# Row operands laid out by the host, later weight folds, and four reordered products in a two-layer graph kernel

## The chip, the cores and the metric

The kernel runs on one core of a Trainium2 chip, as one program with one launch. The metric is the device time of one execution in microseconds (us). The engines have queues of their own and meet only through semaphores: TensorE (PE; its weight loads are shown as PEld) multiplies into eight PSUM banks of 128x512 float32, VectorE (DVE) and ScalarE (ACT) work on tiles and read PSUM, GpSimd (POOL) does small things, and SyncE (SP) issues the transfers.

## The reference

Two layers work on x, 256 tokens of 512 numbers, and 4352 edges between tokens. All arithmetic is float32.

```python
# layer one
xn = ln(x)
adj = zeros(256, 256).at[src, dst].add(1)
x = x + adj @ (xn @ W.T + b) / adj.sum(-1) + linear_attention(xn, W_qkv, random_matrix, W_out, b_out)
h = ln(x); s = softmax(h @ Wg + bg); e = argmax(s)          # 8 experts, one each
x = x + (relu(h @ W1[e] + b1[e]) @ W2[e] + b2[e]) * s[e]
# layer two
xn = ln(x)
x = x + segment_sum((xn @ weight)[src] * edge_weight, dst) + bias + random_feature_attention(xn, w_qkv, w_feat, w_proj)
xn = ln(x); h = ln(xn) * ln1_g + ln1_b
p = softmax(h @ Wr @ codebook.T / 0.7); top 2 of 64 experts, weights w
hmoe = sum over the top 2 of w * (silu(h @ W1[e] + b1[e]) @ W2[e] + b2[e]) + 0.25 * (silu(h @ Ws1 + bs1) @ Ws2 + bs2)
x = x + xn + hmoe + silu((ln(hmoe) * ffln_g + ffln_b) @ Wf1 + bf1) @ Wf2 + bf2
```

## The kernel before, in words

Every float32 operand of a matmul is cut in two parts of a shorter format: ScalarE rounds it to `hi` (`high`, `high_block`), VectorE takes the rest, `lo` = value - `hi` (`low`, `low_block`, `low_half` for half a block). A product is then three matmuls: hi*hi, hi*lo, lo*hi (`mm3`). `grouped` issues those that need no late `lo` first (`early`) and the others last (`after_low`). `turn` transposes a tile of 128 tokens by four matmuls with the identity into PSUM. The tokens are two such tiles, numbered 0 and 1.

The order of all work is written out by hand, per engine. The stages:

1. **Edges** (pass j of 34, `edges(j)`, L496 and L497). VectorE and ScalarE build the one-hot matrices of 128 edges in one of eight buffers; TensorE accumulates the adjacency matrix of both layers from them, four matmuls a pass. Between the passes other work of layer one is woven in, at the passes that the constants at the file's head give: the input's norm `ln0` and its transposes (`TURN_AT`), `fold` (L509: random_matrix multiplied into a 128x512 piece of the query or key weights, eight folds, at `FOLD_AT`), queries, keys (`key` needs the rest of the last fold, `fold_lo`), values, the graph's projection.
2. **Layer one's mixing.** Linear attention gives z for both tiles; then `aggregate` (adjacency times projection, L429 to L431, banks 0 and 1), the transposes of z, `row_sum` (biases by a matmul with a 35-row operand, L604, from rows that `rows0` brings), and the output product of each tile (weights block `OUT0`, banks 2 and 3). VectorE adds: `mixed0` is graph product over degree plus x, `x1` is that plus the output product (L1405). Then norm `ln1` (statistics, a power on GpSimd, `normalize`, L1216), its transpose, three matmuls that fill (`keep_clock`, L464), and the gate's logits (L704).
3. **Layer one's experts.** One product for all experts (weights `UP0`), a gate on VectorE, transposes of the shares (L721) and of the hidden units `h0`, the bias by the shares (`expert_bias`, L738, with operands `cT`, `b2`), the product with `DOWN0`; VectorE makes x2 (L1512) and norm `ln2`.
4. **Layer two's mixing**, with blocks `GNN1`, `K1`, `Q1`, `V1`, `PROJ1`, up to x3 (L1636) and the double norm `ln4` (L1647).
5. **Layer two's experts.** `router` (r), a second small product `lg1` (L888), choice of two on VectorE (`select`), exponentials on ScalarE (L1144), `comb`, its transpose and `spread_halves` (L1423 to L1427), which the loop over experts waits for (`comb1_16`). The loop takes eight laps of products that keep TensorE busy; then sums, norm and the last small network.

Weights come as 1 MB blocks (`stream`) in four buffers on SP's queue, in order; a load waits for VectorE's `raw_used`, the cut of the block that was in its buffer.

The parts that the change touches hang together so: in stage 2 VectorE's queue is `low_half(OUT0, 1)` (L1236), the rests of z, `mixed0` of both tiles, `low_block(UP0)` (L1229), then for each tile x1, statistics, norm; behind that the gate of tile 0, the rest of b2 (`low("b2_0")`), `low_block(DOWN0)`, the gate's weights and the shares' rest (L1221 on `v_hi`). ScalarE cuts b2 after the first turned tile of `ln1`. TensorE in stage 5 (before):

```python
early(bank[2][:, :], units[0][0:2], "a")
turn("ln4", 1, True)
...
early(bank[2][:, :], units[0][2:4], "a", False)
after_low(bank[2][:, :], units[0], "a", "ln4_lo", 1).then_inc(sem("units0"), 1)
```

Of the kernel before, what the change touches and what calls it, by code (L numbers as in the profile page):

```python
# [15 lines left out]
P = 128  # L16
T = 256
# [26 lines left out]
TURN_AT, QUERY_AT, KEY_AT, VALUE_AT = 6, 12, 14, 16  # L44
FOLD_AT = (0, 1, 4, 5, 7, 8, 9, 10)
# [47 lines left out]
def raw_count(r):  # L93
# [43 lines left out]
    "turned": NORMS, "hi": tuple(c for c in CUTS if c[0] != "ln4"), "lo": CUTS,  # L137
# [41 lines left out]
def gnn_kernel(nc, x, edges, stream, cols, small, bg, rows0, rows1, codebook, b2_0, b2_1, wf2, out):  # L179
    with ExitStack() as ctx:  # L180
# [76 lines left out]
        b2_hi, b2_lo = v_hi[0:P, 0:D], v_lo[0:E1 + 1, 0:D]  # L257
        cT_hi, cT_lo = v_hi[0:P, D:D + T], v_lo[0:E1 + 1, D:D + T]
# [46 lines left out]
        def _(sp):  # L305
# [25 lines left out]
            sp.wait_ge(sem("cleared"), 1)  # L331
            for a in (0, REST_ROW):
                sp.dma_start(rows[a:a + UNIT_ROW + 1, ROW_V1, :], rows0).then_inc(sem("rows0_in"), 16)
            load(2)
            sp.wait_ge(sem("cleared"), 2)
            for a in (0, 32, 64):
                sp.dma_start(b2s[a:a + E0, :], b2_0).then_inc(sem("b2_0_in"), 16)
# [88 lines left out]
        def _(pe):  # L426
# [174 lines left out]
            aggregate("agg0_done", 0, 1)  # L601
# [8 lines left out]
            for tt in range(NT):  # L610
                pe.wait_ge(sem("z_hi"), nth("z_hi", tt + 1))
                grouped(bank[2 + tt][:, :], token_parts(v_hi, v_lo, OUT0, tt), "a", "z_lo", tt + 1, False)\
                    .then_inc(sem("o_done"), 1)
# [96 lines left out]
            turn("ln1", 0)  # L710
            keep_clock(3, 0, adj_hi[:, 0, :])
# [52 lines left out]
            pe.wait_ge(sem("ln2_hi"), nth("ln2_hi", 1))  # L764
            early(bank[0][:, :], first, "a")
            turn("ln2", 1)
            after_low(bank[0][:, :], first, "a", "ln2_lo", 1).then_inc(sem("s_done"), 1)
            pe.wait_ge(sem("ln2_hi"), nth("ln2_hi", 2))
# [93 lines left out]
            def router():  # L862
# [3 lines left out]
                grouped(bank[4][0:E1, 0:T], parts, "b", "ln4_lo", 2).then_inc(sem("r_done"), 1)  # L866
# [24 lines left out]
            after_low(bank[3][:, :], units[1], "a", "ln4_lo", 2).then_inc(sem("units0"), 1)  # L891
# [72 lines left out]
        def _(act):  # L964
# [50 lines left out]
            for j in range(ET):  # L1015
# [7 lines left out]
                if j in (8, 9):  # L1023
                    high_turned("ln0", xT_hi, j - 8)
# [16 lines left out]
                if j == 30:  # L1041
                    high("rows", wide_hi[0:STACK, 1024:1024 + D], rows[0:STACK, ROW_V1, :], "rows0_in", 32)
# [44 lines left out]
            for tt in range(NT):  # L1087
                high_turned("ln2", xT_hi, tt)
# [111 lines left out]
        def _(dve):  # L1200
# [52 lines left out]
            dve.memset(rows[0:64, ROW_V1, :], 0.0).then_inc(sem("cleared"), 1)  # L1253
            dve.memset(b2s[:, :], 0.0).then_inc(sem("cleared"), 1)
# [43 lines left out]
            for j in range(ET):  # L1298
# [512 lines left out]
```

## Time and profile before

| | before |
|---|---|
| median of three runs | 266.75 us (266.21 to 266.92) |
| the profiled execution | 266.39 us, of it 264.6 in the span of the profile |
| TensorE busy | 256.6 us, 97% of the span |
| VectorE busy | 209.6 us, 79% |
| ScalarE busy | 136.7 us, 52% |
| GpSimd busy | 17.2 us, 7% |
| mean granted TensorE clock | 0.999 |
| transfers in the second and third of 40 slices | 396 and 395 GB/s |
| chain that ended last, shares | PE 88%, DVE 6%, DMA 2%, issue 1%, ACT 1% |

All times are from the span's start. Busy time of TensorE says where it was occupied, and not that it ran at its peak: matmuls are pipelined, so one of 512 columns lasts 0.39 us and the next starts 0.23 after it. What an instruction costs the engine is therefore read from start to start. The same holds, less so, for VectorE and ScalarE. "L12" is line 12 of the kernel; a helper's line stands for all that call it, so a line is told apart by its tile's name. A bracket at the end of a row is the engine's idle time ahead of it and what ended it.

### The profile page before, as it was taken

What the parts mean: (1) busy time and instruction counts of PE and PEld (TensorE: products, weight loads), DVE (VectorE), ACT (ScalarE), POOL (GpSimd) and SP (SyncE); (2) the same over time, 40 slices, a digit from 0 to 9 for tenths busy, and PEclk for the clock granted to TensorE, in tenths of its full rate; (3) what the DMA queues carried; (4) which work ended last, traced back from release to release, by engine and by line L of the source; (5) the groups of instructions that cost most, each with busy time, mean ns of one, the idle gap of its engine ahead of it and who ended that gap; (6) DMA issues with size and microseconds to landing.
All of it is one profiled execution on the core that took longest, in us unless ns stands there. A gap on an engine that the chain in (4) does not pass through costs nothing.

```text
span 264.6 us, 4310 instructions
## 1 busy us (share of the span) xinstructions
PE 256.6 (97%) x1571; PEld 223.7 (85%) x1571; DVE 209.6 (79%) x403; ACT 136.7 (52%) x210; POOL 17.2 (7%) x29
## 2 busy tenths in 40 slices
PE   6999999999999999999989999999999999999994
PEld 5999988887776799998878989989898898989872
DVE  7889799899899699868788899996676868684053
ACT  6478745767444347685155975434554544442031
POOL 3100000000100037000030000000000000000020
PEclk9999999999999999999999999999999999999999
DMA  5997331004434259504402645875364640000002
GB/s 123 396 395 258 135 118 43 2 0 159 160 120 140 99 192 306 179 2 159 159 0 74 246 151 206 290 308 168 152 239 156 235 159 0 0 0 0 2 0 81
DMA packets 7664, 37.12 MB, mean 140 GB/s; under 512 B 1601, under 2 KB 1857, under 8 KB 3681
## 3 DMA queue, kind: packets, MB, share of 16 engines
q1 hardware_dynamic: 7504, 36.89, 39.4%
q8 instruction: 9, 0.15, 0.2%
q10 hardware_dynamic: 144, 0.03, 0.1%
q14 instruction: 7, 0.05, 0.1%
HBM read 36.40 MB, written 0.52 MB: 140 GB/s over the span
## 4 chain that ended last, share of the span: by engine, by line
PE 88%; DVE 6%; DMA 2%; issue 1%; ACT 1%; SPq 0%; DVEq 0%; ACTq 0%
PE bank L429 21%; PE bank L430 20%; PE bank L431 20%; PE bank L497 6%; PE bank L447 3%; PE bank L496 3%; PE bank L436 3%; PE bank L509 3%; PE bank L438 3%; DMA raw<-stream 2%; PE bank L472 2%; DVE w_lo L1229 1%; PE bank L932 1%; PE bank L944 1%; DVE bnst L1204 1%
## 5 line engine op out<-in xcount | busy, mean ns | idle before, releaser
L1229 DVE TENSOR_TENSOR w_lo<-raw,w_hi 128x2048 fp32r<-128x2048 f32 x29 | 66.1, 2287 | 12.3 <-ACT w_hi L977 12.3
L977 ACT ACTIVATE w_hi<-raw 128x2048 fp32r<-128x2048 f32 x30 | 57.2, 1915 | 18.9 <-PE bank L431 18.9
L429 PE MATMUL bank<-xT_hi,w_hi 128*128 128x256 f32 x176 | 50.5, 287 | 0.0
L430 PE MATMUL bank<-xT_lo,w_hi 128*128 128x256 f32 x176 | 49.6, 282 | 0.0
L431 PE MATMUL bank<-xT_hi,w_lo 128*128 128x256 f32 x176 | 49.6, 282 | 0.0
L429 PEld LDWEIGHTS bank<-xT_hi,w_hi 128*128 128x128 f32 x176 | 33.6, 191 | 0.8 <-DVE w_lo L1229 0.3
L430 PEld LDWEIGHTS bank<-xT_lo,w_hi 128*128 128x128 f32 x176 | 33.6, 191 | 0.4
L431 PEld LDWEIGHTS bank<-xT_hi,w_lo 128*128 128x128 f32 x176 | 33.6, 191 | 0.0
L429 PE MATMUL bank<-w_hi,wide_hi 128*128 128x512 f32 x80 | 31.9, 398 | 0.0
L1078 ACT ACTIVATE fa<-bank,colsb 128x256 f32<-128x256 f32 x40 | 16.7, 476 | 29.2 <-PE bank L431 29.2
L431 PE MATMUL bank<-w_hi,wide_lo 128*128 128x512 f32 x80 | 31.6, 395 | 0.0
L430 PE MATMUL bank<-w_lo,wide_hi 128*128 128x512 f32 x80 | 31.6, 395 | 0.0
L431 PEld LDWEIGHTS bank<-w_hi,wide_lo 128*128 128x128 f32 x80 | 15.0, 188 | 3.7
L429 PEld LDWEIGHTS bank<-w_hi,wide_hi 128*128 128x128 f32 x80 | 15.1, 188 | 3.1
L430 PEld LDWEIGHTS bank<-w_lo,wide_hi 128*128 128x128 f32 x80 | 15.0, 188 | 3.1
L1489 DVE TENSOR_TENSOR fb<-fa,bank 128x512 f32<-128x512 f32 x16 | 11.0, 685 | 8.3 <-ACT fa L1078 8.3
L379 POOL TENSOR_TENSOR rstd<-ve,mhalf 128x1 f32<-128x1 f32 x10 | 6.4, 649 | 83.4 <-DVE ve L1211 83.4
L1506 DVE TENSOR_TENSOR wide_lo<-fb,wide_hi 128x512 fp32r<-128x512 f32 x16 | 11.1, 693 | 0.6
L436 PE MATMUL bank<-w_hi,xT_hi 128*128 128x512 f32 x24 | 9.9, 411 | 0.4 <-ACT xT_hi L986 0.2
L429 PE MATMUL bank<-w_hi,xT_hi 128*128 128x512 f32 x24 | 9.5, 396 | 0.0
L438 PE MATMUL bank<-w_lo,xT_hi 128*128 128x512 f32 x24 | 9.4, 393 | 0.0
L431 PE MATMUL bank<-w_hi,xT_lo 128*128 128x512 f32 x24 | 9.4, 392 | 0.0
(340 smaller groups left out, 545.4 us busy)
## 6 DMA issues: line engine op xcount, KB each, us to landing
raw<-stream SPq DMA_DIRECT2D x31, 1024.0 KB, 4.8
raw<-stream SPq DMA_DIRECT2D x8, 256.0 KB, 6.0
xs<-x SPq DMA_DIRECT2D x2, 256.0 KB, 5.3
rows<-rows SPq DMA_DIRECT2D x1, 512.0 KB, 6.5
rows<-rows SPq DMA_DIRECT2D x1, 256.0 KB, 5.5
out<-xs SPq DMA_DIRECT2D x1, 256.0 KB, 2.0
out<-xs SPq DMA_DIRECT2D x2, 128.0 KB, 2.4
b2s<-b SPq DMA_DIRECT2D x1, 128.0 KB, 8.7
```

Of the source, the lines that this page charges most:

```text
L429: pe.matmul(o, a_hi, b_hi, start=first, stop=False)
L430: pe.matmul(o, a_hi, b_lo, start=False, stop=False)
L431: return pe.matmul(o, a_lo, b_hi, start=False, stop=last)
L436: pe.matmul(o, a_hi, b_hi, start=(first and k == 0), stop=False)
L438: pe.matmul(o, a_hi, b_lo, start=False, stop=False)
L447: ins = pe.matmul(o, x, y, start=False, stop=(k == len(parts) - 1))
L497: ins = pe.matmul(bank[h][:, :], lhs, hot[:, T:3 * T], start=(j == 0), stop=(j == ET - 1))
L977: act.activation(w_hi[i % SLOTS][:, :], raw[:, r % RAWS, :], ACT.Copy).then_inc(sem("hi_cut"), 1)
L1078: act.activation(fa[:, j * 512 + mm * T:j * 512 + (mm + 1) * T], bank[(2 if g else 6) + j][:, mm * T:(mm + 1) * T], func, bias=bias).then_ ...
L1229: dve.tensor_tensor(w_lo[i % SLOTS][:, :], raw[:, raw_index(i) % RAWS, :], f32(w_hi[i % SLOTS][:, :]), ALU.subtract).then_inc(sem("raw_use ...
L1489: dve.tensor_tensor(fb[:, a].rearrange("p (m t) -> p m t", m=2), fa[:, a].rearrange("p (m t) -> p m t", m=2), bank[6 + g % 2][:, 0:T].unsq ...
L1506: dve.tensor_tensor(wide_lo[:, o], fb[:, a], f32(wide_hi[:, o]), ALU.subtract)\
```

## The change: what it does

1. `TURN_AT` goes from pass 6 to 7 and `FOLD_AT` from passes 0, 1, 4, 5, 7 to 10 to passes 4 to 11. VectorE's statistics, norm and rests of the input, and ScalarE's cuts of it, move by one pass with them.
2. `rows0` (35 rows) and `b2_0` (96 rows) are laid out with their zeros by the host: one transfer each in place of two and three, with no wait for clears, and the two clears on VectorE go.
3. `b2` and `cT` lie in the buffers of the key and query features instead of the values', so that ScalarE cuts b2 between the turned z and the cut of `DOWN0`. VectorE takes its rest behind tile 0's `ln1` norm.
4. TensorE's graph product of tile 1 moves from before the row sums to between the output products of the two tiles; the transpose of `ln1` tile 0 moves into tile 1's output product, between its first eight and last four matmuls; `keep_clock` goes. VectorE's `mixed0` of tile 1 and the two halves of the `UP0` cut move to places around tile 0's x1.
5. `ln2`'s tile 0 is cut by ScalarE in two halves, and TensorE starts on each as it comes.
6. The second half of `early` for tile 0 goes ahead of the second `ln4` transpose. The router's `lo` matmuls go behind tile 1's eight early ones, and the second small product behind that tile's last four.

```diff
-TURN_AT, QUERY_AT, KEY_AT, VALUE_AT = 6, 12, 14, 16
-FOLD_AT = (0, 1, 4, 5, 7, 8, 9, 10)
+TURN_AT, QUERY_AT, KEY_AT, VALUE_AT = 7, 12, 14, 16
+FOLD_AT = tuple(range(4, 12))
...
-        b2_hi, b2_lo = v_hi[0:P, 0:D], v_lo[0:E1 + 1, 0:D]
-        cT_hi, cT_lo = v_hi[0:P, D:D + T], v_lo[0:E1 + 1, D:D + T]
+        b2_hi, b2_lo = kf_hi[:, 0:D], kf_lo[0:E1 + 1, 0:D]
+        cT_hi, cT_lo = qf_hi[:, 0:T], qf_lo[0:E1 + 1, 0:T]
...
-            sp.wait_ge(sem("cleared"), 1)
-            for a in (0, REST_ROW):
-                sp.dma_start(rows[a:a + UNIT_ROW + 1, ROW_V1, :], rows0).then_inc(sem("rows0_in"), 16)
+            sp.dma_start(rows[0:STACK, ROW_V1, :], rows0).then_inc(sem("rows0_in"), 16)
             load(2)
-            sp.wait_ge(sem("cleared"), 2)
-            for a in (0, 32, 64):
-                sp.dma_start(b2s[a:a + E0, :], b2_0).then_inc(sem("b2_0_in"), 16)
+            sp.dma_start(b2s[:, :], b2_0).then_inc(sem("b2_0_in"), 16)
...
             for tt in range(NT):
                 turn("z", tt)
-            aggregate("agg0_done", 0, 1)
...
-            for tt in range(NT):
-                pe.wait_ge(sem("z_hi"), nth("z_hi", tt + 1))
-                grouped(bank[2 + tt][:, :], token_parts(v_hi, v_lo, OUT0, tt), "a", "z_lo", tt + 1, False)\
-                    .then_inc(sem("o_done"), 1)
+            mixes = [token_parts(v_hi, v_lo, OUT0, tt) for tt in range(NT)]
+            pe.wait_ge(sem("z_hi"), nth("z_hi", 1))
+            grouped(bank[2][:, :], mixes[0], "a", "z_lo", 1, False).then_inc(sem("o_done"), 1)
+            aggregate("agg0_done", 0, 1)
+            pe.wait_ge(sem("z_hi"), nth("z_hi", 2))
+            early(bank[3][:, :], mixes[1], "a", False)
+            turn("ln1", 0)
+            after_low(bank[3][:, :], mixes[1], "a", "z_lo", 2).then_inc(sem("o_done"), 1)
...
             row_sum(bank[2], 1)
-            turn("ln1", 0)
-            keep_clock(3, 0, adj_hi[:, 0, :])
             logits0(0)
...
-            pe.wait_ge(sem("ln2_hi"), nth("ln2_hi", 1))
-            early(bank[0][:, :], first, "a")
+            for h in range(2):
+                pe.wait_ge(sem("ln2_hi"), nth("ln2_hi", h + 1))
+                early(bank[0][:, :], first[2 * h:2 * h + 2], "a", h == 0)
...
             early(bank[2][:, :], units[0][0:2], "a")
-            turn("ln4", 1, True)
             pe.wait_ge(sem("ln4_hi_act"), 4)
             early(bank[2][:, :], units[0][2:4], "a", False)
+            turn("ln4", 1, True)
             after_low(bank[2][:, :], units[0], "a", "ln4_lo", 1).then_inc(sem("units0"), 1)
...
-            router()
+            router(False)
             early(bank[3][:, :], units[1], "a")
+            router(True)
+            after_low(bank[3][:, :], units[1], "a", "ln4_lo", 2).then_inc(sem("units0"), 1)
...
             ins.then_inc(sem("lg1_done"), 1)
-            after_low(bank[3][:, :], units[1], "a", "ln4_lo", 2).then_inc(sem("units0"), 1)
...
             for tt in range(NT):
                 high_turned("z", v_hi, tt)
+            act.wait_ge(sem("kv_done"), nth("kv_done", 1))
+            high("b2_0", b2_hi[0:96, :], b2s[0:96, :], "b2_0_in", 16)
             high_block(4)
...
                 if tt == 0:
-                    act.wait_ge(sem("o_done"), nth("o_done", 2))
-                    high("b2_0", b2_hi[0:96, :], b2s[0:96, :], "b2_0_in", 48)
                     high_block(6)
...
-            for tt in range(NT):
-                high_turned("ln2", xT_hi, tt)
+            for h in range(2):
+                high("ln2", tile_of(xT_hi, 0)[:, 2 * h:2 * h + 2, :], tile_of_bank(6)[:, 2 * h:2 * h + 2, :], "ln2_turned", 1)
+            high_turned("ln2", xT_hi, 1)
...
-            dve.memset(rows[0:64, ROW_V1, :], 0.0).then_inc(sem("cleared"), 1)
-            dve.memset(b2s[:, :], 0.0).then_inc(sem("cleared"), 1)
...
-                if j in (4, 5):
-                    stats("ln0", x_tiles[j - 4], j - 4, f"x{j - 4}_in", 16)
-                if j in (6, 7):
-                    normalize("ln0", x_tiles[j - 6], j - 6, xn_tiles[j - 6])
-                if j in (10, 11):
-                    low_turned("ln0", xT_lo, xT_hi, j - 10)
+                if j in (5, 6):
+                    stats("ln0", x_tiles[j - 5], j - 5, f"x{j - 5}_in", 16)
+                if j in (7, 8):
+                    normalize("ln0", x_tiles[j - 7], j - 7, xn_tiles[j - 7])
+                if j in (11, 12):
+                    low_turned("ln0", xT_lo, xT_hi, j - 11)
...
-            low_block(3)
...
+            mixed0(0)
+            low_half(UP0, 0)
             for tt in range(NT):
                 dve.wait_ge(sem("o_done"), nth("o_done", tt + 1))
                 dve.wait_ge(sem("mixed0"), tt + 1)
                 dve.tensor_tensor(xs[:, tt, :], bank[2 + tt][:, :], base[:, tt, :], ALU.add).then_inc(sem("x1"), 1)
                 stats("ln1", x_tiles[tt], tt, "x1", tt + 1)
-                if tt == 1:
+                if tt == 0:
+                    mixed0(1)
+                else:
                     low_ln1(0)
                 normalize("ln1", x_tiles[tt], tt, xn_tiles[tt])
+                if tt == 0:
+                    low_half(UP0, 1)
+                    low("b2_0", b2_hi[32:64, :], b2s[32:64, :], b2_hi[32:64, :])
...
             gate_pick(0)
-            low("b2_0", b2_hi[32:64, :], b2s[32:64, :], b2_hi[32:64, :])
             low_block(4)
```

## Rows read from the trace of the kernel before

**Rows 1.** Waits of TensorE: engine, line, awaited; us in total, times, longest

```profile
PE bank L447 <- DVE wide_lo L1221: 0.5, 1, 0.5
PE bank L436 <- ACT xT_hi L986: 0.2, 1, 0.2
```

**Rows 2.** Timeline of the first 28 us: start, length, engine, line, tiles, shape

```profile
1.69 3.44 PE L550 MATMUL bank<-ident 128*128 128x128 f32 x16 [1.69 <-POOL ident L372]
...
5.55 0.28 PE L499 MATMUL bank<-adj_hi 128*128 128x256 f32 x1
...
6.31 0.49 ACT L1021 ACTIVATE static_lo<-static_lo,ew_lo 128x256 fp32r<-128x256 f32 x1
...
6.66 1.08 PE L509 MATMUL bank<-small_raw,raw 128*128 128x64 f32 x8 [0.83 <-DMA raw<-stream]
...
15.65 0.60 PE L472 MATMUL bank<-ident,xn 128*128 128x128 f32 x4
...
16.44 0.59 ACT L986 ACTIVATE xT_hi<-bank 128x512 fp32r<-128x512 f32 x1
...
17.94 0.69 DVE L1221 TENSOR_TENSOR wide_lo<-bank,wide_hi 128x512 fp32r<-128x512 f32 x1 [0.19 <-ACT wide_hi L986]
...
26.13 0.68 DVE L1221 TENSOR_TENSOR wide_lo<-bank,wide_hi 128x512 fp32r<-128x512 f32 x1
...
27.32 0.28 PE L429 MATMUL bank<-wide_hi,xT_hi 128*128 128x256 f32 x1
```

**Rows 3.** Timeline at edge pass 32: its one-hot's last step, its first matmul

```profile
50.03 0.50 ACT L1018 ACTIVATE adj_hi<-adj_hi,ew_hi 128x256 fp32r<-128x256 f32 x1
...
51.04 0.28 PE L496 MATMUL bank<-adj_hi 128*128 128x256 f32 x1
```

**Rows 4.** Timeline from layer one's output products to the expert bias

```profile
59.77 1.21 DVE L1236 TENSOR_TENSOR w_lo<-raw,w_hi 128x1024 fp32r<-128x1024 f32 x1
...
62.10 0.73 PE L604 MATMUL bank<-wide_hi 35*128 35x512 f32 x2
...
62.76 0.50 PE L436 MATMUL bank<-w_hi,v_hi 128*128 128x512 f32 x1
...
65.84 0.69 DVE L1405 TENSOR_TENSOR xs<-bank,base 128x512 f32<-128x512 f32 x1
...
68.40 0.55 DVE L1216 TENSOR_SCALAR xn<-xs,mv,rstd 128x512 f32<-128x512 f32 x1 [0.73 <-POOL rstd L379]
...
68.86 0.68 DVE L1405 TENSOR_TENSOR xs<-bank,base 128x512 f32<-128x512 f32 x1
...
70.34 1.06 PE L704 MATMUL bank<-small_raw,fb 128*128 128x8 f32 x8
...
73.57 2.29 DVE L1229 TENSOR_TENSOR w_lo<-raw,w_hi 128x2048 fp32r<-128x2048 f32 x1
...
79.11 0.29 DVE L1221 TENSOR_TENSOR v_hi<-bank,v_hi 32x128 fp32r<-32x128 f32 x1
...
79.55 0.47 PE L738 MATMUL bank<-v_hi 96*128 96x512 f32 x1
```

**Rows 5.** Timeline at the second transpose of layer two's first norm

```profile
89.60 0.55 DVE L1216 TENSOR_SCALAR xn<-xs,mv,rstd 128x512 f32<-128x512 f32 x1
...
90.21 0.65 PE L472 MATMUL bank<-ident,xn 128*128 128x128 f32 x4
```

**Rows 6.** Timeline from the second ln4 transpose to the loop over experts

```profile
136.74 0.66 PE L472 MATMUL bank<-ident,xn 128*128 128x128 f32 x4 [0.60 <-DVE xn L1647]
...
144.97 0.28 ACT L1144 ACTIVATE wk<-top,wk 128x2 f32<-128x2 f32 x1
...
155.48 0.43 DVE L1427 SCALAR_TENSOR_TENSOR iota<-bank,iota 64x256 f16<-64x256 f32 x1
...
156.43 0.27 PE L429 MATMUL bank<-xT_hi,w_hi 128*128 128x256 f32 x1
```

**Rows 7.** One stretch: us, busy PE, PEld, DVE, ACT, POOL, granted clock, transfers

```profile
134.00:138.00 4.00, 3.25 (x20) 2.50 (x20) 3.75 (x11) 2.77 (x8) 2.14 (x3) 1.00 0.00 0
```

More of the change, by code:

```diff
@@ L136 @@
     "bn": LN, "mv": LN, "var": LN, "rstd": LN, "xn": NORMS,
-    "turned": NORMS, "hi": tuple(c for c in CUTS if c[0] != "ln4"), "lo": CUTS,
+    "turned": NORMS, "hi": tuple((c[0], 3) if c[0] == "ln2" else c for c in CUTS if c[0] != "ln4"), "lo": CUTS,
     "f": (("q", 1), ("k", 1), ("kv", 2), ("k1", 2), ("q1", 2), ("v1", 2)),
@@ L763, in _ @@
             first = token_parts(xT_hi, xT_lo, GNN1, 0)
-            pe.wait_ge(sem("ln2_hi"), nth("ln2_hi", 1))
-            early(bank[0][:, :], first, "a")
+            for h in range(2):
+                pe.wait_ge(sem("ln2_hi"), nth("ln2_hi", h + 1))
+                early(bank[0][:, :], first[2 * h:2 * h + 2], "a", h == 0)
             turn("ln2", 1)
             after_low(bank[0][:, :], first, "a", "ln2_lo", 1).then_inc(sem("s_done"), 1)
-            pe.wait_ge(sem("ln2_hi"), nth("ln2_hi", 2))
+            pe.wait_ge(sem("ln2_hi"), nth("ln2_hi", 3))
             pe.wait_ge(sem("x2"), 2)
@@ L859, in _, with router @@
             grouped(bank[3][:, :], token_parts(v_hi, v_lo, PROJ1, 1), "a", "y1_lo", 2).then_inc(sem("p1_done"), 1)
-            def router():
+            def router(rest):
                 parts = [(st_hi[:, ST_RF + kt * E1:ST_RF + (kt + 1) * E1], st_lo[:, ST_RF + kt * E1:ST_RF + (kt + 1) * E1],
                           xT_hi[:, kt * T:(kt + 1) * T], xT_lo[:, kt * T:(kt + 1) * T]) for kt in range(KT)]
-                grouped(bank[4][0:E1, 0:T], parts, "b", "ln4_lo", 2).then_inc(sem("r_done"), 1)
+                if rest:
+                    after_low(bank[4][0:E1, 0:T], parts, "b", "ln4_lo", 2).then_inc(sem("r_done"), 1)
+                else:
+                    early(bank[4][0:E1, 0:T], parts, "b")
             units = [token_parts(xT_hi, xT_lo, FFN1, tt) for tt in range(NT)]
@@ L1022, in _ @@
                 ins.then_inc(sem("hot_w"), 1)
-                if j in (8, 9):
-                    high_turned("ln0", xT_hi, j - 8)
+                if j in (9, 10):
+                    high_turned("ln0", xT_hi, j - 9)
                 if j in (10, 11, 13, 15):
@@ L1041, in _ @@
                 if j == 30:
-                    high("rows", wide_hi[0:STACK, 1024:1024 + D], rows[0:STACK, ROW_V1, :], "rows0_in", 32)
+                    high("rows", wide_hi[0:STACK, 1024:1024 + D], rows[0:STACK, ROW_V1, :], "rows0_in", 16)
                 if j == 31:
@@ L1392, in _, with mixed0 @@
             dve.wait_ge(sem("degr"), 1)
-            for tt in range(NT):
+            def mixed0(tt):
                 dve.wait_ge(sem("agg0_done"), nth("agg0_done", tt + 1))
@@ L1406, in _ @@
                 stats("ln1", x_tiles[tt], tt, "x1", tt + 1)
-                if tt == 1:
+                if tt == 0:
+                    mixed0(1)
+                else:
                     low_ln1(0)
                 normalize("ln1", x_tiles[tt], tt, xn_tiles[tt])
+                if tt == 0:
+                    low_half(UP0, 1)
+                    low("b2_0", b2_hi[32:64, :], b2s[32:64, :], b2_hi[32:64, :])
             def select(n, tt, k):
@@ L1516, in _ @@
                 else:
-                    low_turned("ln2", xT_lo, xT_hi, 0)
+                    low("ln2", tile_of(xT_lo, 0), tile_of_bank(6), tile_of(xT_hi, 0), 2)
                 normalize("ln2", x_tiles[tt], tt, xn_tiles[tt])
-            low_turned("ln2", xT_lo, xT_hi, 1)
+            low("ln2", tile_of(xT_lo, 1), tile_of_bank(7), tile_of(xT_hi, 1), 3)
             low_block(6)
@@ L1780 @@
     cols = np.zeros((P, COLS), np.float32)
-    rows0 = np.zeros((UNIT_ROW + 1, D), np.float32)
-    rows0[0], rows0[1], rows0[UNIT_ROW] = w["L0_gnn_b"], w["L0_mix_b_out"], w["L0_ffn_b1"].reshape(E0 * DFF)
+    rows0, b2_0 = np.zeros((STACK, D), np.float32), np.zeros((96, D), np.float32)
+    for a in (0, REST_ROW):
+        rows0[a], rows0[a + 1], rows0[a + UNIT_ROW] = w["L0_gnn_b"], w["L0_mix_b_out"], w["L0_ffn_b1"].reshape(E0 * DFF)
+    for a in (0, 32, 64):
+        b2_0[a:a + E0] = w["L0_ffn_b2"]
     b1 = np.concatenate([interleaved(b[:, :, None]) for b in w["L1_ffn_b1"].reshape(-1, D // DFF, DFF)])
@@ L1799 @@
                            w["L1_ffn_bf2"]]),
-        "codebook": w["L1_ffn_codebook"].T, "b2_0": w["L0_ffn_b2"], "b2_1": w["L1_ffn_b2"],
+        "codebook": w["L1_ffn_codebook"].T, "b2_0": b2_0, "b2_1": w["L1_ffn_b2"],
         "wf2": w["L1_ffn_Wf2"],
```

## The prediction

> **What bounds the kernel now.** I read the waits of TensorE first, then the timeline around each of them. TensorE is busy nearly all the time (the table above), so there is little to win: the view of waits names five places where a matmul waited over 0.1 us, and the first lies before any real work. Of the other four two are short, 0.5 and 0.2 us, around layer one's last product and the norm after it [rows 1]; the longer two, a fold behind its weights and a transpose behind the second norm ahead of layer two's experts, are shown below where they lie. So about 2 us of TensorE idling can be attacked, and from about 156 us to the end (the loop over experts and the tail) there is nothing among these waits. The question at each place is who is late next. For that I follow VectorE, which runs without a break for long stretches behind TensorE, and ask whether it can follow when TensorE is early.
>
> **Start: turn and folds later.** Edge pass 0 issues its last matmul at 5.55 and could be followed 0.12 later (that is the pitch of a 128x256 matmul); the fold waits until 6.66 [rows 2]. The gap is 0.99 us. In the new order passes 1 to 3 stand there. TensorE, at 0.70 a pass, asks for their one-hots at 5.67, 6.37 and 7.07; the last of pass 3 is done at 6.80 [rows 2], those of 1 and 2 before it, so the gap closes whole. From there the order is passes of 0.70 and folds of 0.90 as before, so TensorE comes to the queries about one us early, waiting for nothing.
>
> VectorE doesn't gain as much. The second transpose of the input ended at 16.25 [rows 2]; by the same count it starts at 15.38 and ends at 15.98. ScalarE then cuts this tile and the first fold, 0.59 each, to 17.15, and VectorE's rest of the first fold can start there instead of at 17.94. But the rest of the second tile, which lay ahead of it, now lies behind (0.60). From 17.94 to the last fold's rest at 26.13 VectorE ran 8.19 us; so that rest starts at 17.15 + 8.19 + 0.60 = 25.94, only 0.2 earlier, and ends at 26.62. The keys need it; TensorE reaches them at 26.27 and waits until 26.67, where before they began at 27.32. **Gain 0.65.** After that the one-hots must not be late: ScalarE finished that of pass 32 at 50.53 and TensorE used it at 51.04 [rows 3]. With TensorE 0.65 and ScalarE 0.2 earlier, 0.06 of these 0.51 are left. It just fits, so I take 0.65; the bounds are 0.2 (all follows VectorE) and 0.99 (VectorE's order costs nothing).
>
> **Operands laid out by the host.** Two clears on VectorE go, but it waited for the edges' transfer right after them, so nothing is won. SP issues two transfers in place of five, and doesn't wait for the clears. They carry 0.2 MB more, 0.5 us at the 396 GB/s of the table. Ahead of the first folds nothing changes in SP's queue; behind these two come the stream's blocks, whose first reader is the cut in pass 12, 18 us into the span, and their own readers are in pass 30 and later. I take 0; late by the whole 0.5 they would still be early.
>
> **Graph product between the output products** (times of before's clock). Now the two row sums come right after the transposes of z, and with them the wait for the output weights' second half, which VectorE ends at 60.98 [rows 4]. Before, the graph product of tile 1 covered that; now TensorE, free at 60.63, waits 0.40, to 61.03. The row sums take 0.66 (62.10 to 62.76 before), tile 0's output product 2.88 (twelve matmuls of 0.24), so it runs 61.69 to 64.57, and VectorE's sum x1, which came 3.08 after its start, comes at 64.77 instead of 65.84. The first half of the UP0 cut (1.21, by the row of the same half-cut) is done by then.
>
> Then TensorE: graph product 1.45, to 66.0; eight of tile 1's twelve, to 67.9. VectorE: x1 to the norm 2.56, so 67.33, and 0.60 to the transpose, 67.93. These meet, so the three filler matmuls have no gap to fill. Transpose 0.44, last four matmuls 1.0: tile 1's product ends at 69.37 where it ended at 68.4, and its x1 can start at 69.55. On VectorE, behind the norm's 0.46, stand the half cut (1.15 by start to start) and the rest of b2 (0.60 by start to start, as any of 512 columns), also to 69.55. Before it was 68.86: **0.69 later**. From there to the cut of the DOWN0 weights took 4.71 us. Of it the rest of b2 goes (0.60), and 0.2 of waiting for ScalarE's copy of the turned tile. So the cut starts at 69.55 + 4.71 - 0.80 = 73.46 instead of 73.57.
>
> That cut is what counts. From 73.57 VectorE runs in order, without a free stretch over 0.2, to the shares' rest at 79.11 to 79.40, which releases the expert bias at 79.55 [rows 4]. TensorE comes to the gate logits at 69.65 instead of 70.34, 0.69 early, and gives it back by there: it waits 0.2 at the second ln1 transpose, and 0.2 each at the first of h0 and at this bias. **Gain 0.10**; bounds: a gain of 0.69 (logits to logits), a loss of 0.69 (x1 late and nothing given back). ScalarE's cut of b2 moves to a stretch where it idled before the next turned tile; uncovered it would cost 0.6, by the cuts of 512 columns. The load that waits for UP0's whole cut goes out some 3 us later, and its block is cut 13 us after that.
>
> **Layer two's norm by halves.** The matmuls wait 0.2 for ScalarE [rows 1]; half a tile comes sooner. But the transpose of tile 1 then follows at 90.21, when its norm (89.60 to 90.15) is done [rows 5]. TensorE arrived exactly then; now it arrives 0.2 early and waits. **Gain 0**, at most 0.22; the extra ScalarE instruction costs at most 0.28 (the smallest ScalarE instruction of [rows 6]), while VectorE, its next reader, is still in the other tile's statistics.
>
> **Router's rest behind.** The other four matmuls of tile 0's first half fill the 0.60 wait [rows 6]: the transpose goes at 136.93 instead of 136.74, the matmuls behind it 0.73 early. The turned tile, 0.2 later, holds up the router's first products by 0.15, so TensorE is 0.58 ahead at 144. But the second logits now stand behind a rest of 0.95, and end 0.48 later; VectorE's selection with them. ScalarE's exponentials, behind a copy that comes 0.45 earlier, take up most: the second one (144.97 before) waits for the selection, to 145.05. So all of VectorE behind it is 0.08 late, and the spread weights (155.48, to 155.91) are there at 156.05 with the semaphore. TensorE would enter the loop at 155.85 and waits; before it entered at 156.43 [rows 6]. **Gain 0.38**; bounds 0.58 (no wait) and 0 (the 0.48 passed on in full: 156.45).
>
> **Sum.** 0.65 + 0.10 + 0 + 0.38 = 1.13 us. The profiled execution took 266.39 (span 264.6 and 1.8 around it), so 265.26; against the median of the runs, 266.75, it makes **265.6**. The loop and the tail have no wait that an earlier start would meet.
>
> **Rivals.**
> *All of it is kept.* VectorE's chains don't bind: 0.99 + 0.69 + 0.22 + 0.58 = 2.5, 264.3. For it: TensorE is 97% busy and sets the chain of waits nearly everywhere. Against it: [rows 2, 4] show VectorE's last result within 0.2 us of TensorE's need. Chance 0.10.
>
> *Swallowed.* The start follows VectorE (0.2), the second x1's delay isn't quite given back, the later logits are passed on: 0 to 0.5 gained, about 266.5. For it: 0.06 of room at pass 32, and two chains of VectorE of equal length at 69.55. Chance 0.27.
>
> *The clock falls (slower).* The fillers are gone, and TensorE has new waits at 61.0 (0.40) and after. At half clock (1.2 of 2.4 GHz) a stretch t costs t/2: over 2.3 us of it eat the gain. If it lasted as long as the warm-up at the start, 3.44 us for 16 passes [rows 2], each fall would cost 1.7: 267.3 after one, 269.0 after two. Against it: from 134 to 138 TensorE was busy 3.25 of 4 us and its granted clock stayed 1.00 [rows 7]; no new wait is as long as that one. The Trainium skill (TensorE: Matmul & The Clock Gate, Part 1: The HAM clock gate) says the clock goes to half when the engine has been idle, so fillers are worth keeping; by that rule the sum would have such a fall added, by the row none. Chance 0.05.
>
> **How the numbers follow.** Forecast 0.58, rivals 0.10, 0.27 and 0.05. A measurement of this kernel tells 0.3% (0.8 us) from no change. Of the forecast 0.08 ends short of that; the swallowed case all does. One fall of the clock is within it, two are not; I count 0.01 and 0.04. Faster 0.60, same 0.36, slower 0.04. The range leaves out most of the first rival and the falls: 264.7 to 266.6, which holds the forecast's own 265.1 to 266.1.
>
> **What would show it.** No wait before the first fold; a short one of 0.4 at the keys; one at the row sums; the expert bias held by the shares' rest, the second ln2 transpose by its norm, the loop's entry by the spread weights. Wrong would be: one-hots late near pass 32, the x1 of tile 1 more than 0.7 us behind where the start's shift puts the old one, or a granted clock under 1.00 before 250.

## The result, and the profile after

The changed kernel took **267.68 us** (median of five runs, 267.39 to 267.91), the kernel before 266.73 beside it (266.21 to 266.92): a ratio of 1.0043, 95% interval 1.0033 to 1.0054. The forecast of 265.6, a gain, was wrong: it is a loss of about 1 us, 0.9 to 1.4 by the interval. The profiled execution took 267.41 with a span of 265.4.

The waits of TensorE in the trace after, the answer to [rows 1] (what it waited for; us in total, times, longest):

```profile
PE bank L468 <- DVE xn L1220: 1.7, 2, 1.4
PE bank L546 <- POOL ident L368: 1.7, 1, 1.7
PE bank L443 <- DVE wide_lo L1225: 0.5, 1, 0.5
PE bank L600 <- DVE w_lo L1240: 0.2, 1, 0.2
```

The two old waits, for the fold's weights and ahead of the second ln4 transpose, are gone. In their place TensorE waits 1.7 us for layer one's two norms, 1.4 of it for the first. The wait at the row sums (L600) had been forecast; the view counts 0.2 of idle time in it, from start to start it is 0.40.

The timeline after, at the places of [rows 2 to 6]:

```profile
5.90 0.63 PE L493 MATMUL bank<-adj_hi 128*128 128x512 f32 x1
6.33 0.41 PE L495 MATMUL bank<-adj_hi 128*128 128x256 f32 x1
...
9.50 1.00 PE L505 MATMUL bank<-small_raw,raw 128*128 128x64 f32 x8
...
16.32 0.60 PE L468 MATMUL bank<-ident,xn 128*128 128x128 f32 x4
...
27.53 0.38 PE L425 MATMUL bank<-wide_hi,xT_hi 128*128 128x256 f32 x1
...
51.34 0.36 PE L492 MATMUL bank<-adj_hi 128*128 128x256 f32 x1
...
53.31 0.40 PE L493 MATMUL bank<-adj_lo 128*128 128x512 f32 x1
...
64.04 1.09 PE L443 MATMUL bank<-w_hi,v_lo 128*128 128x512 f32 x4
...
66.12 0.39 PE L427 MATMUL bank<-proj_hi,adj_lo 128*128 128x512 f32 x1
...
66.55 0.69 DVE L1409 TENSOR_TENSOR xs<-bank,base 128x512 f32<-128x512 f32 x1 [2.06 <-PE bank L427]
...
69.71 0.66 PE L468 MATMUL bank<-ident,xn 128*128 128x128 f32 x4 [1.36 <-DVE xn L1220]
...
71.53 0.69 DVE L1409 TENSOR_TENSOR xs<-bank,base 128x512 f32<-128x512 f32 x1
...
73.28 0.69 DVE L1225 TENSOR_TENSOR xT_lo<-fb,xT_hi 128x512 fp32r<-128x512 f32 x1
...
73.44 0.95 POOL L375 TENSOR_TENSOR rstd<-ve,mhalf 128x1 f32<-128x1 f32 x1 [4.37 <-DVE ve L1215]
...
74.42 0.55 DVE L1220 TENSOR_SCALAR xn<-xs,mv,rstd 128x512 f32<-128x512 f32 x1 [0.44 <-POOL rstd L375]
...
75.68 2.28 DVE L1233 TENSOR_TENSOR w_lo<-raw,w_hi 128x2048 fp32r<-128x2048 f32 x1
...
81.65 0.47 PE L736 MATMUL bank<-kf_hi,qf_hi 96*128 96x512 f32 x1
...
92.30 0.66 PE L468 MATMUL bank<-ident,xn 128*128 128x128 f32 x4
...
158.19 0.38 PE L425 MATMUL bank<-xT_hi,w_hi 128*128 128x256 f32 x1 [0.22 <-issue]
```

Rows of the kernel before that the readings need beside [rows 2 to 6]:

```profile
52.92 0.40 PE L497 MATMUL bank<-adj_lo 128*128 128x512 f32 x1
...
70.76 0.55 POOL L379 TENSOR_TENSOR rstd<-ve,mhalf 128x1 f32<-128x1 f32 x1 [2.39 <-DVE ve L1211]
...
70.88 0.69 DVE L1221 TENSOR_TENSOR xT_lo<-fb,xT_hi 128x512 fp32r<-128x512 f32 x1 [0.20 <-ACT xT_hi L986]
...
88.86 0.68 DVE L1221 TENSOR_TENSOR xT_lo<-bank,xT_hi 128x512 fp32r<-128x512 f32 x1
...
89.02 0.55 POOL L379 TENSOR_TENSOR rstd<-ve,mhalf 128x1 f32<-128x1 f32 x1 [3.10 <-DVE ve L1211]
```

Three things are to be seen. At the start the first edge passes run slowly: 0.43 from one matmul to the next at 5.90, where 512 columns take 0.23 later. The keys come at 27.53, later than before. In the middle, x1 of tile 0 (66.55) starts when the last aggregate matmul (66.12) is done, and not when its own product is (the last four matmuls from 64.04, so the last starts at 64.74). VectorE idled 2.06 for it, and its row names that aggregate (L427) as what it waited for. And GpSimd's second reciprocal root (the power in the norm, L375) takes 0.95; in the kernel before, at the same place (70.76), it took 0.55.

The end hides another thing. From the start of the last matmul to the end of the span it took 4.16 us before (260.41 to 264.57) and 3.10 after (262.33 to 265.43), with the same instructions in it. That matmul and the transfers from 260.0 to the span's end, first of the kernel before (a row of a queue gives packets, MB and share; the row of `out` the median time to landing):

```profile
260.41 0.38 PE L944 MATMUL bank<-wf2s,fb 128*128 128x256 f32 x1
...
q14 instruction: 1, 0.01, 0.6%
...
out<-xs SPq DMA_DIRECT2D x2, 128.0 KB, 2.4
```

and the kernel after, from 262.0 to the span's end, where the row of queue 14 is missing:

```profile
262.33 0.38 PE L947 MATMUL bank<-wf2s,fb 128*128 128x256 f32 x1
...
q1 hardware_dynamic: 432, 0.52, 43.8%
...
out<-xs SPq DMA_DIRECT2D x2, 128.0 KB, 1.9
```

Before, an 8 KB packet of instructions went through the transfer engines at 262.77, ahead of the output's last packet. Of the output's 48 completions (counts on a semaphore) 47 had come by 263.11; the last came at 264.18. After, all 48 came by 265.03, 0.01 after the one before it, and the instructions' packet followed at 266.53, past the span's end. So the loss ahead of the end is larger than the total tells: a gain of 1.06 at the end stands against it.

### The profile page after: what moved, and what is told of

Read it like the earlier page. It is cut to its first block, busy times and chain, and to the rows that moved or that the text cites. A ratio compares the mean times of both kernels' runs of the same rounds, so it can differ in the third digit from the quotient of the medians.

```text
span 265.4 us, 4301 instructions
## 1 busy us (share of the span) xinstructions
PE 257.8 (97%) x1568; PEld 223.9 (84%) x1568; DVE 208.5 (79%) x402; ACT 136.8 (52%) x211; POOL 17.7 (7%) x29
## 4 chain that ended last, share of the span: by engine, by line
PE 84%; DVE 11%; issue 2%; ACT 1%; POOL 1%; DVEq 0%; POOLq 0%
PE bank L425 20%; PE bank L426 20%; PE bank L427 20%; PE bank L493 5%; PE bank L443 3%; PE bank L432 3%; PE bank L492 3%; PE bank L434 2%; DVE w_lo L1233 2%; DVE wide_lo L1225 1%; PE bank L546 1%; PE bank L505 1%; PE bank L468 1%; DVE w_lo L1240 1%; PE bank L935 1%
## 5 line engine op out<-in xcount | busy, mean ns | idle before, releaser
L1233 DVE TENSOR_TENSOR w_lo<-raw,w_hi 128x2048 fp32r<-128x2048 f32 x28 | 63.8, 2286 | 12.3 <-ACT w_hi L980 12.3
L427 PE MATMUL bank<-xT_hi,w_lo 128*128 128x256 f32 x176 | 49.6, 282 | 0.0
L427 PEld LDWEIGHTS bank<-xT_hi,w_lo 128*128 128x128 f32 x176 | 33.6, 191 | 0.0
L427 PE MATMUL bank<-w_hi,wide_lo 128*128 128x512 f32 x80 | 31.6, 396 | 0.0
L427 PEld LDWEIGHTS bank<-w_hi,wide_lo 128*128 128x128 f32 x80 | 15.0, 188 | 3.7
L375 POOL TENSOR_TENSOR rstd<-ve,mhalf 128x1 f32<-128x1 f32 x10 | 6.9, 702 | 84.5 <-DVE ve L1215 84.5
L427 PE MATMUL bank<-w_hi,xT_lo 128*128 128x512 f32 x24 | 9.4, 392 | 0.0
```

The costliest lines, as they stand in the source:

```text
L427: return pe.matmul(o, a_lo, b_hi, start=False, stop=last)
L1233: dve.tensor_tensor(w_lo[i % SLOTS][:, :], raw[:, raw_index(i) % RAWS, :], f32(w_hi[i % SLOTS][:, :]), ALU.subtract).then_inc(sem("raw_use ...
```

## The experiments

Theory: x1 of tile 0 waits for the wrong product. The products of the aggregate and of the output are counted on one semaphore, as the table SERIES["done"] says. The wait for the first output product is for a number of counts that assumes both aggregates ahead of it. With the second aggregate issued behind it, the number is reached one product too late. (By the same table the wait of tile 1's `mixed0` for its aggregate is reached one product too early, by the first output product. It does no harm only because VectorE comes to it behind x1 of tile 0; elsewhere such a count would let wrong data be read.) The rivals: VectorE's order is itself too long, or the start loses the time. Each timed run below (five rounds) is compared with the kernel before on its own chip, where that took 266.16 to 266.21. The bracket behind a ratio is its 95% interval.

**Own count.**

```diff
-             ("agg0", 2), ("o", 2),
+             ("o", 2),
```

> The changed kernel with one edit: the aggregate products of layer one count on a semaphore of their own, so that the wait for the first output product ends with that product and not with the aggregate product of tile 1 that is now issued behind it. Theory (shared count): VectorE's x1 of tile 0 starts within 0.4 us of the last matmul of its output product (in the changed kernel 1.4 us later, at the end of the aggregate product), the 1.5 us wait of TensorE ahead of the first ln1 transpose shrinks under 0.3, and the time falls by 1.2 to 1.6 us, from 267.7 to about 266.3. Rival (VectorE's order is the limit): x1 comes early, but the half cut, the rest of b2 and GpSimd's reciprocal root that takes 0.95 beside VectorE hold the second tile, and less than 0.6 comes back: 267.1 or more. Rival (the loss is the start's): no change, 267.6.

Measured: 265.87, ratio 0.9986 (0.9974 to 0.9998). Its timeline:

```profile
52.67 0.40 PE L493 MATMUL bank<-adj_lo 128*128 128x512 f32 x1
...
64.54 0.69 DVE L1409 TENSOR_TENSOR xs<-bank,base 128x512 f32<-128x512 f32 x1 [0.68 <-PE bank L443]
...
67.70 0.66 PE L468 MATMUL bank<-ident,xn 128*128 128x128 f32 x4
...
71.27 0.69 DVE L1225 TENSOR_TENSOR xT_lo<-fb,xT_hi 128x512 fp32r<-128x512 f32 x1
...
71.43 0.94 POOL L375 TENSOR_TENSOR rstd<-ve,mhalf 128x1 f32<-128x1 f32 x1 [4.36 <-DVE ve L1215]
...
72.41 0.55 DVE L1220 TENSOR_SCALAR xn<-xs,mv,rstd 128x512 f32<-128x512 f32 x1 [0.44 <-POOL rstd L375]
...
90.29 0.66 PE L468 MATMUL bank<-ident,xn 128*128 128x128 f32 x4
```

x1 now follows the output product (L443, the last of which starts at 64.11) by 0.43, and the transpose has no wait. Between the ratio of the changed kernel and this one lie 1.5 us; between the two traces, from the last edge matmul to the second ln2 transpose, 1.37 (38.99 and 37.62). The shared count is shown, and it is the largest loss.

**The graph product's part undone.** (the old order of these products, with fillers, ScalarE's cut of b2 and VectorE's cuts where they were)

```diff
             for tt in range(NT):
                 turn("z", tt)
-
+            aggregate("agg0_done", 0, 1)
...
-            grouped(bank[2][:, :], mixes[0], "a", "z_lo", 1, False).then_inc(sem("o_done"), 1)
-            aggregate("agg0_done", 0, 1)
...
             mixed0(0)
-            low_half(UP0, 0)
+            mixed0(1)
+            low_block(3)
...
```

> The changed kernel with the graph product and the output products of layer one put back in their old order (with the fillers, ScalarE's cut of b2 behind the output products and VectorE's old order of the cuts there); the new start, the halves and the router's new order stay. Theory (the loss lies in this part, by the shared count): x1 of tile 1 comes 2.2 to 2.7 us after that of tile 0 as before, the expert bias 2.1 us earlier than in the changed kernel less what the start adds, and the time is 1.5 to 1.9 us under the changed kernel's: 265.8 to 266.2. Rival (the loss is the start's later clock): it stays within 0.4 us of the changed kernel, 267.3 or more.

Measured: 265.08, ratio 0.9962 (0.9947 to 0.9976). This is under what the theory gave, and a gain of 1.0 us on the kernel before, though in the next two runs the start and the router alone give none. Something else in the change gains about a microsecond; the end of the span was the place to look. Against the changed kernel the ratios give 2.2 us, give or take 0.5, the traces 1.70 (38.99 and 37.29); the chance of the start, below, is in the ratios and not in that stretch of the traces.

**Start alone, and router alone.** (each put into the kernel before)

```diff
-TURN_AT, QUERY_AT, KEY_AT, VALUE_AT = 6, 12, 14, 16
-FOLD_AT = (0, 1, 4, 5, 7, 8, 9, 10)
+TURN_AT, QUERY_AT, KEY_AT, VALUE_AT = 7, 12, 14, 16
+FOLD_AT = tuple(range(4, 12))
...
```

> The kernel before with the new order of the start alone (transposes of the input one pass later, the folds behind passes 4 to 11, the steps of VectorE and ScalarE moved with them). My step: the gap ahead of the first fold closes and 0.2 to 0.65 us is gained, 266.1 to 266.5. Rival (the gap was hidden by the half clock): in the changed kernel the full clock began 2.3 us later than in the kernel before, the passes that fill the gap run at half speed, and the keys come 0.2 us later than before: 266.7 to 267.0. If the clock's start is by chance, it begins here anywhere from 4.6 to 6.9 us, whatever the order.

Measured: 266.55, ratio 1.0008 (0.9994 to 1.0022).

```diff
...
-            router()
+            router(False)
             early(bank[3][:, :], units[1], "a")
+            router(True)
+            after_low(bank[3][:, :], units[1], "a", "ln4_lo", 2).then_inc(sem("units0"), 1)
...
```

> The kernel before with the new order around layer two's router alone. My step: 0.38 us gained, with TensorE's 0.6 us wait ahead of the second ln4 transpose gone and a wait of 0.3 to 0.4 for the spread weights ahead of the loop: 266.35. In the comparison of the two traces 0.23 came: 266.5. Rival (the later selection is passed on in full): 266.7, nothing gained. Since its start is that of the kernel before, its trace also shows again when the full clock begins there (4.6 us).

Measured: 266.19, ratio 1.0001 (0.9992 to 1.0011). Both are within what can be told from no change. The router's waits went as forecast: none of 0.6 ahead of the second ln4 transpose, one of 0.38 at the loop's entry. Its size is taken from the traces, below.

**Host-laid operands alone**, in the kernel before:

```diff
-            sp.wait_ge(sem("cleared"), 1)
-            for a in (0, REST_ROW):
-                sp.dma_start(rows[a:a + UNIT_ROW + 1, ROW_V1, :], rows0).then_inc(sem("rows0_in"), 16)
+            sp.dma_start(rows[0:STACK, ROW_V1, :], rows0).then_inc(sem("rows0_in"), 16)
...
-            dve.memset(rows[0:64, ROW_V1, :], 0.0).then_inc(sem("cleared"), 1)
-            dve.memset(b2s[:, :], 0.0).then_inc(sem("cleared"), 1)
...
```

> The kernel before with the host-laid operands alone (two transfers of SP in place of five, no clears). My step said 0. Theory now (the load of instructions at the end): in the kernels whose SP issues three transfers fewer, the last 8 KB load of instructions comes after the output has landed; in the others it is in the transfer engines' queues just ahead of the last packet of the output, which then lands 1.07 us later. So here the last matmul starts where the start's clock puts it, but from it to the end it takes 3.1 us and not 4.2, and the time falls by 0.8 to 1.1 us: about 265.2 where the kernel before is 266.2. Rival (the shorter end belongs to the other parts that the changed kernel has): 4.2 us at the end, no change within 0.3.

Measured: 265.11, ratio 0.9958 (0.9946 to 0.9971). From the last matmul to the end 3.10: the whole gain is this part's, and it lies at the end. Which instructions count was still a guess, so SP's five transfers were put back in the kernel without the graph product's part (shown for b2 alone):

```diff
...
-            sp.dma_start(b2s[:, :], b2_0).then_inc(sem("b2_0_in"), 16)
+            for a in (0, 32, 64):
+                sp.dma_start(b2s[a:a + 32, :], b2_0[a:a + 32, :]).then_inc(sem("b2_0_in"), 16)
```

> The kernel without the graph product's part (new start, host-laid operands, halves, router), with the two host-laid operands brought by five transfers again, the same bytes and no clears. Theory (the load of instructions): SP's stream is again three instructions longer, the 8 KB load again lies ahead of the output's last packet, and the time rises by about 1.07, from 0.9962 to about 1.000 of the kernel before. Rival (fewer clears or bytes, or anything else of the host-laid operands): it stays at 0.996.

Measured: 265.34, ratio 0.9968 (0.9956 to 0.9980), and 3.10 at the end. SP has as many instructions as before, and the end stays short: that theory fell. What was left is VectorE, which loses the two clears. Host-laid operands with two, and with one, tiny clear put there:

```diff
+        extra = sb("extra", [P, 2])
...
+            dve.memset(extra[:, 0:1], 0.0)
+            dve.memset(extra[:, 1:2], 0.0)
```

> The kernel before with the host-laid operands alone, and with two clears of one column of an unused tile on VectorE where the two large clears were. With five transfers of SP again the end stayed short, so the count of SP's instructions isn't it. Theory now (VectorE's stream): the late 8 KB load is VectorE's next block of instructions; in every trace with the long end VectorE has 534 instructions, in every one with the short end 532 or 533. With 534 again here, the load lies ahead of the output's last packet, from the last issue to the last landing it takes 2.45 us and not 1.42, and the time rises by about 1.05 us, from 0.9958 to 0.9998 of the kernel before. Rival (the large clears' time, or other effects of the host-laid operands): 1.42 at the end and 0.996.

> The same with one such clear: 533 instructions on VectorE. Theory (VectorE's stream, with its edge between 533 and 534): 1.42 us at the end and 0.996. Rival (each instruction counts a little, or the clears themselves do): half of the difference, 0.998.

Measured: with two 266.48, ratio 1.0008 (0.9998 to 1.0018); with one 265.14, ratio 0.9963 (0.9951 to 0.9976). One clear of one column, beside another, costs 1.2 us; the other costs nothing. The transfers from 260.0 to the span's end, of the kernel with two:

```profile
q14 instruction: 1, 0.01, 0.4%
...
out<-xs SPq DMA_DIRECT2D x2, 128.0 KB, 2.4
```

and with one, from 259.0 to the span's end, again without a row of queue 14 (its packet comes at 264.02, past the end at 262.93):

```profile
q1 hardware_dynamic: 432, 0.52, 37.5%
...
out<-xs SPq DMA_DIRECT2D x2, 128.0 KB, 1.9
```

So it is the length of VectorE's stream. The traces count 534 instructions of VectorE, waits included, in each kernel with the long end (4.11 to 4.21), 532 or 533 in each with the short one (3.09 to 3.10). The packet's record doesn't name the engine that it is for; that it is VectorE's follows from these counts and from the two runs with clears.

**Rest read from the bank** in PSUM, and not from the copy of it in SBUF, the memory that holds the tiles (with the own count):

```diff
-                low("ln1", tile_of(xT_lo, tt), tile_of(fb, tt), tile_of(xT_hi, tt), tt + 1)
+                low("ln1", tile_of(xT_lo, tt), tile_of_bank(6 + tt), tile_of(xT_hi, tt), tt + 1)
```

> The changed kernel with the aggregate's own count, and VectorE's rest of layer one's turned tiles read from the PSUM bank instead of the copy in SBUF. Theory (two operands in SBUF keep GpSimd waiting): GpSimd's second reciprocal root of layer one's norm takes 0.55 again instead of 0.95, TensorE's 0.5 wait ahead of the second ln1 transpose falls to about 0.1, and 0.3 to 0.4 us come: 0.9972 of the kernel before, where the own count alone gave 0.9986. Rival (GpSimd is slow there for its own reasons, or VectorE's chain is late anyway): 0.95 again, or the wait moves to the expert bias, and the time stays at 0.9986.

Measured: 265.51, ratio 0.9969 (0.9956 to 0.9981). Its timeline:

```profile
53.62 0.40 PE L493 MATMUL bank<-adj_lo 128*128 128x512 f32 x1
...
72.20 0.69 DVE L1225 TENSOR_TENSOR xT_lo<-bank,xT_hi 128x512 fp32r<-128x512 f32 x1
...
72.35 0.55 POOL L375 TENSOR_TENSOR rstd<-ve,mhalf 128x1 f32<-128x1 f32 x1 [4.36 <-DVE ve L1215]
...
72.94 0.55 DVE L1220 TENSOR_SCALAR xn<-xs,mv,rstd 128x512 f32<-128x512 f32 x1
...
90.81 0.66 PE L468 MATMUL bank<-ident,xn 128*128 128x128 f32 x4
```

With one operand from PSUM the same VectorE instruction, 0.69 long in both, lets GpSimd's root end in 0.55, and VectorE no longer waits. The kernel before agrees at the norm ln2: with an operand from PSUM, begun 0.16 ahead of the root (88.86 and 89.02), the root took 0.55. The traces give 0.43 (37.62 to 37.19); the ratios give 0.45, but their intervals overlap, so the traces decide.

**Old start, and the best combination.** The new start was taken out of the kernel without the graph product's part, and of the one with both repairs (own count and bank):

```diff
-TURN_AT, QUERY_AT, KEY_AT, VALUE_AT = 7, 12, 14, 16
-FOLD_AT = tuple(range(4, 12))
+TURN_AT, QUERY_AT, KEY_AT, VALUE_AT = 6, 12, 14, 16
+FOLD_AT = (0, 1, 4, 5, 7, 8, 9, 10)
```

> The kernel without the graph product's part, with the old start put back too (so host-laid operands, halves and router stay). Theory (what the new start gains depends on when the full clock begins, 4.6 to 6.9 us by chance in six traces, in old and new order alike; from those traces the new order ends the edge passes 0.64 earlier at 4.62 and 0.29 later at 5.99): on average the same as with the new start, 0.9962 within 0.0015, and the last edge pass between 52.6 and 52.9. Rival (the new start gains its 0.65 in the timed runs): 0.65 us slower, 0.9986.

> The changed kernel with the aggregate's own count, VectorE's rest of layer one's turned tiles read from the PSUM bank, and the old start. Theory: host-laid operands (VectorE's shorter stream) 1.07, router 0.2, graph product with both repairs 0.1, and the start's gap where the clock's late begin doesn't cost: 0.9948 to 0.9960, from the last edge pass at 52.7 to the last matmul 207.3. Rival (the graph product's part still loses to the old order): 0.997 or more.

Measured: 264.96, ratio 0.9958 (0.9944 to 0.9972), and 265.21, ratio 0.9957 (0.9945 to 0.9970). Both beat both kernels; neither beats the host-laid operands alone (0.9958). From the last edge matmul to the last matmul the best one takes 207.35, as expected. Three pairs of timed runs differ in the start alone: with both repairs (0.9969 and 0.9957), without the graph product's part (0.9962 and 0.9958), and the kernel before (1.0008 and 1). The new start is 0.1 to 0.3 us slower in each, and each is within what can be told from no change.

**The start a second time**, for its trace:

> The kernel before with the new start alone, a second time, for one more trace of when the full clock begins: 4.6 to 6.0 us in four traces with the old start, 4.9 to 7.6 in six with the new one. If the begin is by chance, anywhere in 4.6 to 7.6; if the new order delays it, over 6 more often than not. The last edge pass starts at 52.43 plus 0.45 of what the begin lies behind 4.94.

Measured: one run of 266.82, with the last edge matmul at 53.39 where the expectation gives 53.36. All fourteen traces, by the order of the start (us from the span's start; the clock's record in a trace begins with the full clock):

| order | full clock from | first fold | last edge matmul |
|---|---|---|---|
| old (kernel before) | 4.62 | 6.66 | 52.92 |
| old | 5.13 | 6.46 | 52.72 |
| old | 5.53 | 6.18 | 52.45 |
| old | 5.68 | 6.38 | 52.64 |
| old | 5.99 | 6.39 | 52.64 |
| old | 7.25 | 6.54 | 53.09 |
| old (best) | 7.25 | 6.55 | 53.08 |
| new | 4.94 | 8.61 | 52.43 |
| new | 5.43 | 8.86 | 52.67 |
| new | 5.80 | 9.04 | 52.84 |
| new (kernel after) | 6.90 | 9.50 | 53.31 |
| new | 7.01 | 9.58 | 53.39 |
| new | 7.52 | 9.82 | 53.64 |
| new | 7.57 | 9.80 | 53.62 |

The old order at its latest clock, in the kernel with two clears:

```profile
5.90 0.63 PE L494 MATMUL bank<-adj_hi 128*128 128x512 f32 x1
6.33 0.41 PE L496 MATMUL bank<-adj_hi 128*128 128x256 f32 x1
6.54 1.35 PE L506 MATMUL bank<-small_raw,raw 128*128 128x64 f32 x8
```

The clock rises between 4.62 and 7.25 in the old order and between 4.94 and 7.57 in the new. It is later than 6 in two of seven traces and in four of seven: too few to tell whether the new order shifts it, so that stays open. With the new order every microsecond of delay costs 0.45 at the last edge matmul, since passes run at about half speed in it (0.43 for 512 columns against 0.23). With the old order a delay up to 6 costs nothing: TensorE is waiting for the fold's weights, which come between 6.2 and 6.7 whatever the clock does. In the rows above pass 0 is so slow that the fold follows it without a gap: there is no idle time left to fill. By these rows I estimate that the new start wins 0.2 to 0.6 where the clock rises by 5.13, loses 0.1 to 0.3 from 5.53 to 5.99, and about 0.4 at 7.25 (53.09 against 52.43 + 0.45 x 2.31 = 53.47).

## Why the prediction was wrong

Parts of the way, each from a start to a start in one trace, so that the start's chance is left out of the later ones:

| part | forecast | measured | from |
|---|---|---|---|
| start | gain 0.65 | none on the whole (timed: loss of 0.2, give or take 0.4) | the table above; 0.39 lost in the profiled pair |
| operands laid out | 0 | gain 1.06 | last matmul to end, 4.16 and 3.10 |
| graph product | gain 0.10 | loss 1.70 | last edge matmul to second ln2 transpose, 37.29 and 38.99 |
| of it, shared count | not seen | loss 1.37 | 38.99 and 37.62 |
| of it, GpSimd's root | not seen | loss 0.43 | 37.62 and 37.19 |
| norm by halves | 0 | 0 | 37.29 both without the graph product's part |
| router's rest | gain 0.38 | gain 0.10 | first ln4 transpose to last matmul, 127.02 to 127.06 in six traces with the old order, 126.89 to 126.96 in eight with the new |

For the profiled pair: 0.39 (start) + 1.70 (graph product) - 0.10 (43.18 and 43.08 between the two transposes; over the traces that stretch varies from 43.04 to 43.19, in either order) - 0.07 (router, 127.02 and 126.95) - 1.06 (end) = 0.86, and the spans differ by that.

**Graph product: the step that failed** is "VectorE's sum x1 [...] comes at 64.77 instead of 65.84". TensorE did all as forecast: the wait of 0.40 at the row sums, product, aggregate, eight matmuls. But x1 came at 66.55, where the start's 0.38 of lateness (at the row sums, 61.42 against 61.03) would put it at 65.15. I read the wait's name and not what it counts. Everything behind followed: x1 of tile 1 at 71.53, the cut of DOWN0 at 75.68, the expert bias at 81.65. Of the prediction's signs of being wrong this one came: that x1 is 2.3 behind where the start's lateness puts the old one (68.86 + 0.38). The other two did not: the one-hots were in time near pass 32 (51.34, no idle time ahead of it), and the clock held. The second error was in the line "Of it the rest of b2 goes (0.60), and 0.2 of waiting": the 0.2 did go, but with it VectorE's rest moved from 0.12 behind GpSimd's root to 0.16 ahead of it, and the root took 0.4 longer. With both repaired the part gives 37.19 and 37.20, a gain of 0.1, as the sum had it.

The GPSIMD Engine Reference of the Trainium skill (1. Specifications) says that GpSimd shares its SBUF interfaces with VectorE, and that VectorE's instructions with two inputs in SBUF contend with it. The traces agree: 0.95 beside one with two, 0.55 beside the same with one.

**Operands laid out: the step that failed** is "I take 0". The two clears do cost nothing where they stand. What they cost is at the other end, where VectorE's next block of instructions is loaded: with 534 instructions ahead of the output's last packet, with 533 after it. That the change took out just enough instructions is luck; without it the kernel would have been 1.06 slower still. The load's packet takes 0.3 to 0.4 us. The packet of the last count goes at 263.23 and the count stands 0.95 later, where in the kernel after it is 0.36 (264.67 and 265.03); why that is, and so more than half of the 1.07, stays open. The Trainium skill (Runtime: NRT & Kernel Launch, Instruction fetch mechanics) says that an engine fetches its next block by a transfer of its own and that this is mostly hidden; here it was not, by 1.07 us.

**Start: a term mis-sized, by what it took for granted.** "The gap closes whole" is right, the first fold at 8.61 in the trace with the earliest clock of the new order, 8.47 by the step's pitch (four passes stand there, 1 to 4, and not "passes 1 to 3"; the fourth's one-hots were in time too); there the keys come at 26.64 (forecast 26.67), held by the last fold's rest as forecast, and the last edge matmul 0.49 ahead of the kernel before. But the pitch that the step used, 0.12 from a 128x256 matmul to the next, was one at full clock, and the trace of before happened to have the earliest clock of fourteen. The Trainium skill (TensorE: Matmul & The Clock Gate, Part 1: The HAM clock gate) says that the time of this rise differs from run to run, by 500 ns to either side. The traces agree that it differs, and not on the size: 2.95 us lie between the earliest and the latest.

**Norm by halves** went as forecast, with TensorE waiting for the norm ahead of the transpose at 92.30. **Router's rest** had its mechanism right. Of the forecast 0.38, TensorE was 0.25 early at the loop's entry (from the first ln4 transpose 23.04 before, 22.79 in the run of the router alone), and 0.10 at the last matmul. About 0.1 of that went at the entry itself: behind the wait the first matmul is 0.22 ahead of the next (158.19 and 158.41; before, 0.11), which the step left out. The timed run can't tell the rest from nothing. **The clock** did not fall with the fillers gone: the granted clock is 1.00, as in [rows 7], from its rise to the last matmul in every trace, through the waits of 1.36 and 0.36.

## What to carry to other kernels

When two instructions change places, list every counter that either of them raises, and recount each wait on it: a wait names a count, not an instruction, and can end too early as well as too late. In this kernel a gap ahead of the full clock was cheap time, and one trace didn't show how long it was; look at several before filling such a gap. And when an edit changes only how many instructions an engine has, look for the loads of instructions in the transfer queues at the end, where the output's last packet has nothing to hide behind.

## What the runs showed of the hardware that was not expected

- One instruction more on VectorE, a clear of one column, cost 1.2 us (0.9963 to 1.0008): an 8 KB packet of instructions, by these runs the engine's next ones, then went through the transfer queues ahead of the last 1 KB packet of the output.
- GpSimd's operation on 128x1 took 0.95 us instead of 0.55 beside a VectorE instruction with both operands in SBUF that had begun 0.16 before it; where that one began 0.12 after it, in the kernel before, it took 0.55. Whether the order decides is not shown: no run changed it alone.
- TensorE's full clock began between 4.62 and 7.57 us in fourteen traces of kernels whose warm-up matmuls are the same.
